# Batch 0's first feed-forward on four engines, and the first exponentials after half of the keys are masked

## What was changed

Of batch 0's 16 units ScalarE makes 11 and GpSimd clips 5; seven are weighed by TensorE, each as a matmul with a diagonal matrix that ScalarE makes ahead, and nine by VectorE, which then adds TensorE's sum. Transposes, projections and norms of batch 0 are put in another order. The second half of the keys is masked on VectorE in place of ScalarE. Statistics and norms of batch 1 move behind the values of batch 0; its transposes, projection and sums (5, 8 and 3 of them before, now 7 behind block 0 and 9 behind block 1) and its outputs (in block 2 at steps 10 and 12, now 13 and 15) move too.

```diff
@@ -258,8 +260,11 @@
         nc.vector.tensor_scalar(core.minus_b[:], core.b_pre[:], -1.0, None, ALU.mult)
         ch.step(nc.vector.tensor_tensor(core.w2_b[:], core.w2[:], core.b_pre[:], ALU.mult))
         ch.wait()
+        clipped = FirstFfn.ON_POOL
+        ch.step(nc.vector.reduce_sum(core.b2_first[:], core.w2_b[:, clipped[0]:clipped[-1] + 1:clipped[1] - clipped[0]], AX_X))
         ch.step(nc.vector.reduce_sum(core.b2_clip[:], core.w2_b[:], AX_X))
         ch.wait()
+        ch.step(nc.vector.tensor_tensor(core.b2_first[:], core.b2_first[:], core.b2[:], ALU.add))
         nc.vector.tensor_tensor(core.b2_clip[:], core.b2_clip[:], core.b2[:], ALU.add).then_inc(core.biases_made, 1)
         core.landed(dve, "bout")
...
-    def mask_first(self, act, i):
-        act.wait_ge(self.rot_done, 2 * i + 1)
-        self.core.nc.scalar.activation(self.k[:, self.columns(i)], self.k_all[:, self.columns(i)], ACT.Copy, scale=self.mask[:, 0:1])\
+    def mask_first(self, act):
+        act.wait_ge(self.rot_done, 1)
+        self.core.nc.scalar.activation(self.k[:, self.columns(0)], self.k_all[:, self.columns(0)], ACT.Copy, scale=self.mask[:, 0:1])\
             .then_inc(self.masked_act, 1)
+
+    def mask_second(self, dve):
+        self.core.landed(dve, "head_mask")
+        dve.wait_ge(self.rot_done, 4)
+        self.core.nc.vector.tensor_scalar(self.k[:, self.columns(1)], self.k_all[:, self.columns(1)], self.mask[:, 0:1], None, ALU.mult)\
+            .then_inc(self.masked_dve, 1)
...
@@ -625,7 +638,7 @@
         if first and u == 0:
             pe.wait_ge(self.rot_done, 2 * half + 2)
         if first and half == 0 and u in (0, TPB):
-            pe.wait_ge(self.masked_act, u // TPB + 1)
+            pe.wait_ge((self.masked_act, self.masked_dve)[u // TPB], 1)
...
@@ -708,7 +721,9 @@
         a.open(ctx)
         side = norm.side = SideBanks(a.ps_side, 1)
         early = SideBanks(a.ps, 8)
-        first_ffn = [FfnOfBatch(core, b, b * TPB, GROUP, 4 * b + 2, a.work) for b in range(B)]
+        places = [a.p[:, n // 2, n % 2, :] for n in range(2 * a.PB)]
+        places += [tile[:, half * GT:(half + 1) * GT] for tile in (a.q, a.k_all, a.k) for half in range(2)] + [a.rest[:, n, :] for n in range(2)]
+        first_ffn = [FirstFfn(core, 0, 0, GROUP, 2, a.work, places), FfnOfBatch(core, 1, TPB, GROUP, 6, a.work)]
...
@@ -720,22 +735,23 @@
                     norm.turn(pe, i)
                 first_ffn[0].project(pe)
                 a.sum_rows(pe, early)
-                a.sum_heads(pe, early)
+                first_ffn[0].weigh(pe)
                 core.landed(pe, "wout_0")
-                pe.wait_ge(setup.set, 3)
+                pe.wait_ge(setup.set, 4)
                 for half in range(2):
                     first_ffn[0].output(pe, half)
-                for i in (2, 3):
-                    norm.turn(pe, i)
-                norm.side = side
                 core.landed(pe, "w_qkv")
                 take_v = []
                 for i in (0, 1):
+                    norm.turn(pe, i + 2)
+                    if i:
+                        a.sum_heads(pe, early)
                     pe.wait_ge(norm.ready, i + 3)
                     qk, v = a.project(pe, early, i, range(4 * i, 4 * i + 4), 7 - i)
                     for s in range(4):
                         qk(s)
                     take_v.append(v)
+                norm.side = side
...
@@ -758,12 +774,12 @@
                     if w > UNITS and u == 5:
                         a.turn(pe, side, n - 1)
 
-                    if n == 0 and u in (8, 10):
-                        norm.turn(pe, 4 + (u - 8) // 2)
-                    if (n, u) == (0, 12):
+                    if n == 0 and u in (13, 15):
+                        norm.turn(pe, 4 + (u - 13) // 2)
+                    if (n, u) == (1, 7):
                         first_ffn[1].project(pe)
-                    if n == 2 and u in (10, 12):
-                        first_ffn[1].output(pe, (u - 10) // 2)
+                    if n == 2 and u in (13, 15):
+                        first_ffn[1].output(pe, (u - 13) // 2)
...
@@ -832,6 +848,7 @@
                 setup.gpsimd(pool)
                 a.fill(pool)
                 first_ffn[0].base(pool)
+                first_ffn[0].clip(pool)
                 for i in (0, 1):
...
@@ -851,25 +868,22 @@
             @block.scalar
             def _(act):
                 setup.scalar(act)
-                act.wait_ge(setup.set, 3)
+                act.wait_ge(setup.set, 4)
                 norm.side = early
                 for i in (0, 1):
                     norm.root(act, i)
+                first_ffn[0].make_diagonals(act)
                 for i in (0, 1):
                     norm.copy(act, nc.scalar.copy, i)
                 act.wait_ge(core.biases_made, 1)
-                for h in range(INNER):
-                    first_ffn[0].relu(act, h)
+                first_ffn[0].relus(act)
                 for i in (2, 3):
                     norm.root(act, i)
                 for i in (2, 3):
                     norm.copy(act, nc.scalar.copy, i)
-                for i in (4, 5):
-                    norm.root(act, i)
                 nc.scalar.preload_act_table(ACT.Exp)
                 core.landed(act, "head_mask")
-                for i in (0, 1):
-                    a.mask_first(act, i)
+                a.mask_first(act)
                 for w in range(TOTAL):
                     n, u = w // UNITS, w % UNITS
                     a.exp(act, w)
...
@@ -891,44 +905,45 @@
                 a.square_weights(dve)
                 norm.side = early
                 first_ffn[0].take(dve)
-                for h in range(INNER):
-                    first_ffn[0].add(dve, h)
-                    if h == 1:
+                for n in range(len(FirstFfn.ON_DVE)):
+                    first_ffn[0].add(dve, n)
+                    if n == 1:
                         a.bound_rows(dve, early)
-                    if h == 4:
-                        a.raise_flag(dve, ch, early)
-                for half in range(2):
-                    first_ffn[0].finish(dve, half)
-                    norm.stats_of(dve, ch, 2 + half)
+                first_ffn[0].add_weighed(dve)
+                first_ffn[0].finish(dve, 0)
+                norm.stats_of(dve, ch, 2)
+                first_ffn[0].finish(dve, 1)
+                norm.normalise(dve, ch, 2)
+                norm.stats_of(dve, ch, 3)
+                norm.normalise(dve, ch, 3)
                 norm.side = side
-                for i in (2, 3):
-                    norm.normalise(dve, ch, i)
-                for i in (2, 3):
-                    core.landed(dve, f"x{i}")
-                    norm.stats_of(dve, ch, 2 + i)
+                a.raise_flag(dve, ch, early)
                 core.landed(dve, "rope_cos", "moe_iota")
                 for i in (0, 1):
                     a.rope(dve, early, i)
+                a.mask_second(dve)
                 a.shift_vector(dve, 0)
                 for i in (0, 1):
                     a.take_v(dve, early, i)
                 for i in (4, 5):
+                    core.landed(dve, f"x{i - 2}")
+                    norm.stats_of(dve, ch, i)
+                norm.invert(dve, ch, 4)
+                for i in (4, 5):
                     norm.normalise(dve, ch, i)
                 for i in (4, 5):
                     norm.copy(dve, nc.vector.tensor_copy, i)
-                first_ffn[1].take(dve)
-                for h in range(0, 5):
-                    first_ffn[1].add(dve, h)
                 for n in range(len(a.BLOCKS)):
                     if n == LAST:
                         a.shift_vector(dve, 1)
                     a.finish(dve, side, n)
 
                     if n == 0:
-                        for h in range(5, 13):
+                        first_ffn[1].take(dve)
+                        for h in range(0, 7):
                             first_ffn[1].add(dve, h)
                     if n == 1:
-                        for h in range(13, INNER):
+                        for h in range(7, INNER):
                             first_ffn[1].add(dve, h)
                         for half in range(2):
                             first_ffn[1].finish(dve, half)
...
-    ON_ACT = (True, False, False, False, True)
-    SUMS = (2, 1, 1, 1, 1)
+    ON_ACT = (None, False, False, False, True)
+    STEPS = (10, INNER, INNER, INNER, INNER)
...
+        self.sums = work[:, 1, 0:self.width]
+        self.steps_before = sum(self.STEPS[:run])
         (self.based, self.s_done, self.s_read, self.relu_done, self.clipped, self.added, self.out_done, self.out_read) = core.ffn_semaphores
         self.units_before = INNER * self.ON_ACT[:run].count(self.on_act)
...
     def output(self, pe, half):
         core = self.core
         bank = self.norm.side.take(pe, ("ffn_out", self.run, half), self.out_read, 2 * self.run + half + 1)
-        pe.wait_ge(self.added, self.steps_before + INNER + self.SUMS[self.run] - 1)
```

(102 more changed lines are left out.)

## The computation

```python
x = x + 0.5 * ffn(layernorm(x))        # x: (2, 1024, 128); this one, for batch 0, is changed
x = x + attention(layernorm(x))        # 16 heads of 8, rotary positions
x = x + 0.5 * ffn(layernorm(x))
x = x + 0.5 * moe(layernorm(x))        # then a Mamba-2 block in both directions, and the experts again
...
def ffn(x):                            # M = 64, INNER = 16
    s = einsum('btd,dm->btm', x, Win) + bin_
    h = relu(s[..., None] * W1 + b1)
    g = einsum('btmh,mh->btm', h, W2) + b2
    return einsum('btm,md->btd', g, Wout) + bout
def attention(x):
    q, k, v = x @ W_qkv.T + b_qkv      # q and k are then rotated
    w = softmax(q @ k.T / sqrt(8))
    return w @ v
```

## Where the time went without the edit

| | before |
|---|---|
| time, median of 3 runs | 886.84 us (883.33 to 890.82) |
| the profiled execution's own time | 875.61 us |
| its span in the profile | 873.8 us |
| TensorE busy | 732.9 us, 84% |
| VectorE busy | 512.9 us, 59% |
| ScalarE busy | 553.7 us, 63% |
| GpSimd busy | 321.6 us, 37% |

### Its profile

One profiled execution on the slowest core, in us unless ns is written; L12 is line 12 of the kernel. 1 busy time (PEld: TensorE's weight loads), 2 busy tenths in 40 slices (PEclk: granted clock), 3 DMA queues, 4 the chain that ended last, 5 costly groups with the idle time before them and its releaser, 6 DMA issues.

```text
span 873.8 us, 13671 instructions
## 1 busy us (share of the span) xinstructions
PE 732.9 (84%) x4312; PEld 393.4 (45%) x4312; DVE 512.9 (59%) x1506; ACT 553.7 (63%) x957; POOL 321.6 (37%) x346
## 2 busy tenths in 40 slices
PE   2499999989999888895889797997988958789980
PEld 1332222212233224553555465675676846456650
DVE  7778443215855746741667389796897957434341
ACT  4367997889989973632467776967867524333440
POOL 5070003301000524344222566573763740644343
PEclk9899999999999998998999898998999969999996
DMA  4046833521691201111210100000000010111313
GB/s 127 2 175 167 175 97 66 208 84 49 222 242 51 81 29 51 37 43 41 76 27 21 53 21 2 1 1 1 1 2 1 28 51 20 56 49 54 88 43 92
DMA packets 63373, 57.55 MB, mean 66 GB/s; under 512 B 8261, under 2 KB 51386, under 8 KB 63041
## 3 DMA queue, kind: packets, MB, share of 16 engines
q1 hardware_dynamic: 57888, 47.84, 19.6%
q0 software_dynamic: 5120, 8.68, 3.1%
q10 hardware_dynamic: 288, 0.10, 0.0%
HBM read 28.64 MB, written 29.05 MB: 66 GB/s over the span
## 4 chain that ended last, share of the span: by engine, by line
PE 28%; DVE 11%; issue 9%; ACT 5%; POOL 5%; DMA 2%; another core or an unknown queue 0%; SPq 0%; POOLq 0%; DVEq 0%; ACTq 0%
PE ps_main L1467 11%; PE ps_main L1497 7%; DVE mb_act L1821 2%; PE ps_side L1785 2%; PE ps_main L1428 1%; POOL moe_slots L1394 1%; PE ps_main L1853 1%; PE ps_main L1463 1%; POOL mb_z L1997 1%; DMA moe_back<-moe_rows 1%; DVE moe_hid L1492 1%; POOL mb_y_in L1995 1%; PE ps_main L1538 1%; DVE mb_y_in L1985 1%; POOL moe_rows L1565 1%
## 5 line engine op out<-in xcount | busy, mean ns | idle before, releaser
L647 ACT ACTIVATE attn_p<-attn_ps 128x1024 f32<-128x1024 f32 x256 | 241.4, 1047 | 34.9 <-PE attn_ps L662 25.9
L1467 PE MATMUL ps_main<-moe_xsT,moe_w 128*128 128x320 f32 x384 | 129.4, 464 | 21.7 <-issue 14.4
L662 PE MATMUL attn_ps<-attn_p,attn_v 128*32 128x512 f32 x1024 | 138.3, 611 | 5.7 <-issue 5.4
L1492 DVE TENSOR_TENSOR moe_hid<-moe_act_h,ps_main 128x320 f32<-128x320 f32 (+1 forms) x128 | 62.0, 485 | 112.6 <-ACT moe_act_h L1477 47.1
L1477 ACT ACTIVATE moe_act_h<-ps_main 128x320 f32<-128x320 f32 (+1 forms) x128 | 55.1, 433 | 109.1 <-PE ps_main L1467 65.7
L1394 POOL DMA_INDIRECT moe_slots<-rows,moe_scatter_at x64 | 64.1, 1002 | 101.8 <-issue 32.8
L1467 PEld LDWEIGHTS ps_main<-moe_xsT,moe_w 128*128 128x128 f32 x384 | 69.1, 197 | 55.8 <-issue 35.8
L640 PE MATMUL attn_ps<-attn_q_rows,attn_k_rows 64*128 64x512 bf16 x448 | 84.5, 390 | 11.1 <-ACT attn_p L647 5.0
L640 PEld LDWEIGHTS attn_ps<-attn_q_rows,attn_k_rows 64*128 64x128 bf16 x448 | 20.2, 93 | 133.4 <-ACT attn_p L647 116.8
L1497 PE MATMUL ps_main<-moe_hid,moe_w 128*128 128x320 f32 (+1 forms) x256 | 75.0, 464 | 3.6 <-DVE moe_hid L1492 3.6
L1565 POOL DMA_INDIRECT moe_rows<-moe_y,moe_dest x48 | 46.1, 961 | 79.6 <-ACT moe_y L1558 54.7
(11 more groups left out here) (238 smaller groups left out, 1356.2 us busy)
## 6 DMA issues: line engine op xcount, KB each, us to landing
moe_slots<-zeros SPq DMA_DIRECT2D x4, 1380.0 KB, 13.1
attn_q_rows<-attn_q_parts SPq DMA_DIRECT2D x36, 128.0 KB
attn_k_rows<-attn_k_parts SPq DMA_DIRECT2D x36, 128.0 KB
moe_w<-in_w SPq DMA_DIRECT2D x3, 1536.0 KB, 11.7
moe_rows<-zeros SPq DMA_DIRECT2D x4, 1024.0 KB, 14.9
moe_back<-moe_rows SPq DMA_DIRECT2D x16, 256.0 KB, 2.9
attn_q_parts<-attn_parts SPq DMA_DIRECT2D x4, 768.0 KB, 3.8
attn_k_parts<-attn_parts SPq DMA_DIRECT2D x4, 768.0 KB, 5.3
```

What stands on the lines that cost most here:

```text
L647: self.core.nc.scalar.activation(self.p[:, w % self.PB, :, :].rearrange("p a n -> p (a n)"), self.ps_s[:, w % self.SB, :, :].rearrange("p ...
L662: ins = self.core.nc.tensor.matmul(self.ps_av[32 * i:32 * i + 32, :], self.v[:, b * TPB + kt, HGROUPS * i + m, :], self.p[:, w % self.PB, ...
L1467: self.core.nc.tensor.matmul(ps[:, w % 2, 0:CAP], wt[:, e, c * P:(c + 1) * P], self.xsT[:, u % 2, :], start=True, stop=True).then_inc(self ...
L1492: self.core.nc.vector.tensor_tensor(self.hid[rows, u % 2, c, :], self.act_h[rows, w % 2, :], bank[rows, w % 2, 0:CAP], ALU.mult)\
```

## A guess before measuring

The prediction took a serial chain at the start, then TensorE, nearly always busy from the first value matmuls at 53.02 us, to set the end. Its terms, -5 at the start and +5 in block 2, summed to no change: 886 us, 881 to 891.

## Measured

Run time went up by 0.96%.

| | before | after |
|---|---|---|
| time, median of 24 runs each | 883.14 us | 892.10 us |
| the profiled execution's own time | 875.61 us | 891.02 us |
| its span | 873.8 us | 889.2 us |
| TensorE busy | 732.9 us | 747.4 us |
| VectorE busy | 512.9 us | 512.4 us |

The ratio is 1.0096, with a 95% interval of 1.0071 to 1.0121: about 8.5 us slower (6 to 11). The two profiled executions differ by 15.4 us, more than the medians. Of that the attention holds 8.9 us: its last block's values are copied at 329.32 us before and at 338.22 after. The rest lies behind the attention, where the two programs do the same work, and is not explained here.

The account below looks back on a forecast made before the run.

Parts of the forecast that it names:

- 5 us gained in the first 53 us: Kernel start: the first value matmuls come some 5 us earlier than 53.02 us, held by VectorE's rotation.
- 5 us lost in a later wait: Block 2: nine of batch 1's sums, 1.245 us each, end at 105.1 us; TensorE waits about 5 us before the output.
- batch 0's sums end 3.3 us earlier: Kernel start: batch 0's sums end at 24 to 25 us in place of 28.26, a gain of about 3.3 us.
- ScalarE's eleven units: Batch 0's sums: eleven units take ScalarE 7.8 us, to 23.0 us, where 16 took 11.40.
- the rival: Batch 0's sums: TensorE's seven diagonal products at 1.7 us each would end at 28 us, at half that near 24.
- Finishing and normalising the first group ahead of the second's statistics: Kernel start, batch 0: this order gives about 2 us more, beyond the sums' 3.3.
- The first exponential: Kernel start: it comes 7 us earlier than 50.91 us, no longer waiting for the second mask.
- The way to slower: Diagonal products at slow clock throughout, start gains only 1 us, stall stays: 891 to 896 us; slower by over 1%: 0.08.

## Looking back

### Why the prediction was wrong

The prediction was 886 us, within 881 to 891, as the sum of 5 us gained in the first 53 us and 5 us lost in a later wait. Measured were 892.10 us against 883.14, a ratio of 1.0096 (1.0071 to 1.0121).

**The main cause: TensorE waits in the attention's third block for batch 1's sums.** The change leaves nine of the sixteen sums for the time behind the second block; they start at 95.02 us and end at 106.30, and TensorE stands idle for 5.35 us, from 101.10, in front of the output matmuls that need the last one. The prediction had this step and its size (about 5 us), from 1.245 us for each sum, and that held. What it missed is what comes after. TensorE idle, the granted clock falls from 1.00 between 105 and 106 us and stands at 0.50 (1.2 GHz, the lower of its two levels) until 112. So the output matmuls take 2.05 us in place of 1.16, a group of value matmuls 1.94 in place of 1.06, and all groups up to 112.8 us together 2.6 us more than at 1.00. The term was 7.9 us and not 5. "TensorE: Matmul & The Clock Gate" in the Trainium skill (Part 1) says that the array's default state is the slow one and that activity releases it; the trace agrees, with the fall late in the 5.35 us wait and 1.00 again from 113 us on, with TensorE at work since 106.45.

Two runs show that this is the cause. With the sums given more time, and the rest of the change kept, the wait is 0.38 us, the third block ends 6.92 us earlier, and the kernel is level with the one before (ratio 0.9995, 0.9952 to 1.0037). With the late sums put alone into the kernel before, the wait is 5.36 us, the third block ends 7.43 us later (5.97 by the end of the attention), and the ratio is 1.0056 (1.0012 to 1.0100).

**The step that failed: the 5 us gained at the start.** The prediction let batch 0's sums end 3.3 us earlier, at 24 to 25 us. They ended at 29.21 against 28.26 before. It priced ScalarE's eleven units (7.8 us, held: done at 23.0) and looked for the rival in the diagonal products, TensorE's seven products with a diagonal matrix, at TensorE's slow clock. It took the first projection of batch 0 (four matmuls in 1.97 us at 12.34 us) for that slow clock and a product for 1.7 us; the granted clock was 1.00 there and from 12 to 30 us in both kernels, and the last products start 0.86 us apart. That misreading shaped the rival and not the sum. It gave GpSimd's five clips no price at all. Each took 2.06 us where ScalarE makes a unit in 0.71; five in a row end at 25.58 us, and three products stand behind the last, the sum on VectorE behind those. With three clips in place of five, ScalarE making the other two units, the products ended at 25.58 us in place of 29.0 and the first value matmuls came 3.1 us earlier. "GPSIMD Engine Reference" in the Trainium skill (section 4.1) calls work with one input roughly line-rate on this engine. These clips have one tensor input and took about three times ScalarE's 0.71 us, nearly four times the 0.54 us of VectorE's clip of the same size for batch 1, and 1.8 times the 1.15 us of GpSimd's own two-input subtraction; here the measurement decides.

**A wait that the prediction did not see.** The change puts the small sum that decides whether scores need a shift behind the first projections on TensorE, and its reader on VectorE ahead of the rotation. VectorE then idles 5.41 us, and the rotation starts at 43.55 us, where it could have followed the projections. The diff showed both moves. The slow clock adds to it: TensorE stood idle for 1.32 us in front of the value projections, and these took 3.53 us, mostly at a granted clock of 0.50, in place of 2.05 at 1.00. With the small sum early again (batch 1's sums had more time in both runs compared), the value projections took 2.05 us in place of 3.27 and the first value matmuls came 2.7 us earlier.

**What held.** Finishing and normalising the first group ahead of the second's statistics was given 2 us; the projections start at 36.52 us in place of 38.79 although the sums end 0.95 later, so it was worth 3.2. The first exponential came earlier, by 1.8 us and not 7, and it was rightly said that the value matmuls and not the exponentials carry the time. They came 2.4 us later and not 5 earlier. Of these 2.4, 1.3 were won back by the end of the second block; the kernel before loses 1.21 us there, where TensorE stands idle until 73.37 us while VectorE, busy with sums, ends its copy of the first block's values at 73.27. With all three faults mended (the sums, the flag and the clips), the first value matmuls start at 49.92 us, 3.1 earlier than in the kernel before, and the ratio to it is 0.9955 (0.9911 to 0.9998).

So the sum, by the ends of blocks: predicted -5 + 5 = 0, measured +2.4 - 1.3 + 7.9 = +9.0. The way to slower that the prediction named (891 to 896 us) has the right size by luck: it blamed diagonal products at the slow clock, and the last of them ran at full pace (1.02 us each), late and not slow.

### What to carry to other kernels

When work is shared among engines, price every engine's part from a row of the same operation with the same kind of operands, and take the longest; the engine that got the fewest units may be the one that ends last. When an in-order queue gets a small reader or a wait moved ahead of long work, look up when its producer now runs. A wait of TensorE in a dense stretch costs its length and then the slow clock behind it, here 5.35 us and 2.5 more.

### What the runs showed of the hardware

A clip on GpSimd (128x512 float32, one tensor and two operands from SBUF columns) took 2.06 us, the last one too, for the end of which VectorE was idle; one clip took 2.59 us, in the run with the small sum for the heads early again. GpSimd's multiplication of the same size by constants, with a bf16 result, took 0.62 us; which of the two differences makes it quicker is not shown. While GpSimd works from SBUF, a small VectorE operation can last as long as GpSimd's: the 128x2 product of `b_qk` started at 12.05 us and took 2.31 us beside a GpSimd addition of 2.54 us (11.80 to 14.34). In the run with batch 1's sums given more time it came just behind that addition and took 0.15. The Trainium skill, "SBUF — State Buffer" (the section on SBUF's two separate sides), describes a shared pair of ports that one of the two engines holds for a whole instruction; that row agrees. VectorE's 512-wide additions beside the clips do not: three in a row took 1.08, 0.75 and 1.10 us, against 0.75 without GpSimd beside them, so none was held up for a clip's 2.06 us, and here the measurement decides.
